# Routed attention block: one scaled copy of the codes, and the last sequence's output products moved between its last transposes

### Which function is being tuned?

```python
xn = layernorm(x)                                    # x: (32, 256, 128)
q, k, v = xn @ wq, xn @ wk, xn @ wv                  # 16 query heads, 4 key/value heads, D = 64
logits = xn @ wr                                     # 4 nodes per head and token
tk_vals, tk_idx = top_k(logits, 2)
tk_w = softmax(tk_vals)
member = one_hot(tk_idx, 4).sum(-2) > 0
pos = cumsum(member) - member                        # a token's position within its node
for n in range(4):
    qr, kr = rope(q, pos[..., n]), rope(k, pos[..., n])
    scores = (qr @ kr.T) * SCALE
    mk = member[..., n]                              # a key counts only if it belongs to node n
    scores = where(causal & mk, scores, -1e9)
    outs[n] = softmax(scores) @ v
y = sum over the token's two nodes of tk_w * outs    # a token uses its own two nodes alone
attn = y @ wo
s = xn @ Win + bin_
h = relu(s[..., None] * W1 + b1)
ffn = (einsum('btmh,mh->btm', h, W2) + b2) @ Wout + bout
return x + attn + ffn
```

### Which lines change?

The query's and the key's codes become the same tile, slot times 32768 in bf16, which ScalarE copies once for each sequence. Both sides of a pair's room are filled from it by one DMA for each head with a repeated source. A row of constants, 32768 on the query's side and -32768 on the key's, stands in rows 32 and 96 of each room, so that the product is 2^30 - 2^30 = 0 for the same node and -2^30 otherwise. Four memsets in the prologue of GpSimd write these rows, and SyncE waits for them. The semaphore `code_made` now counts one for each sequence.
For the last sequence a new function, `project_last`, does the 16 output products in seven pieces between the last transposes and products with the values.

```diff
--- before.py
+++ after.py
@@ -14,6 +14,7 @@
 M, INNER = 64, 16
 SCALE = float(D) ** -0.5
 BIG = 1.0e9
+CODE = 32768.0
 EPS = 1.0e-5
 ROUND = 12582912.0
 TURN = 6.283185
@@ -115,7 +116,7 @@
         wslot = sb("wslot", [128, 2, NB, NH, 2])
         pos_bf = sb("pos_bf", [128, NB, 2, NH], bf16)
         posT = sb("posT", [PARTS * 2 * NH, N], bf16)
-        code = sb("code", [64, 2, 2, 2 * N], bf16)
+        code = sb("code", [64, 2, 2 * N], bf16)
         code_pair = sb("code_pair", [128, 4, 2, 2 * N], bf16)
 
         whole = sb("whole", [128, 2 * N])
@@ -244,10 +245,11 @@
                 H, r = b * HP + hp, hp % 4
                 wait(sp, scores_mm, 3 * H - 9)
                 if hp == 0:
-                    sp.wait_ge(code_made, 2 * b + 2)
+                    sp.wait_ge(code_made, b + 1)
+                both = lambda t: t.rearrange("p (o j) -> p o j", o=1).broadcast_to([ND, 2, 2 * N])
                 for h in range(2):
                     head = 2 * hp + h
-                    sp.dma_start(code_pair[64 * h:64 * h + ND, r], code[ND * head:ND * head + ND, par]).then_inc(code_in[r], 16)
+                    sp.dma_start(code_pair[64 * h:64 * h + ND, r], both(code[ND * head:ND * head + ND, par])).then_inc(code_in[r], 16)
 
             def replicate(b, hp, par):
 
@@ -289,7 +291,7 @@
                     sp.dma_start(room[:, 0:seqs * N].rearrange("p (t n e) -> p t n e", t=seqs, n=NB), x_tok[:, at:at + seqs]).then_inc(landed, 16)
                     at += seqs
                 sp.dma_start(x_out[:, 0], x_tok[:, 0:1]).then_inc(x_out_in[0], 16)
-                sp.wait_ge(zeroed, 1)
+                sp.wait_ge(zeroed, 5)
                 replicate(0, 0, 0)
                 replicate(0, 1, 0)
                 place(0, 0, 0)
@@ -380,7 +382,7 @@
 
             def transpose_positions(nb):
                 pe.wait_ge(pos_made, nb + 1)
-                pe.wait_ge(code_made, 2 * nb + 2)
+                pe.wait_ge(code_made, nb + 1)
                 for part in range(PARTS):
                     for blk in range(NB):
                         last = mm(p_misc[2 * NH * part:2 * NH * part + 2 * NH, 128 * blk:128 * blk + 128],
@@ -484,6 +486,19 @@
                 if part == 2:
                     last.then_inc(out_mm, 1)
 
+            def project_last(b, par, lo, hi):
+
+                if lo == 0:
+                    pe.wait_ge(out_read, b)
+                    pe.wait_ge(relu_made, HC * b + HC)
+                if hi > HC:
+                    pe.wait_ge(yT_made, HP * b + hi - HC)
+                for n in range(lo, hi):
+                    features, weights = (hT[:, n, :], w2_out[:, n, :]) if n < HC else (yT[:, par, n - HC, :], wo_sb[:, n - HC, :])
+                    last = mm(p_misc[:, 0:256], weights, features, start=(n == 0), stop=(n == HC + HP - 1))
+                if hi == HC + HP:
+                    last.then_inc(out_mm, 1)
+
             def transpose_out(b):
                 pe.wait_ge(outT_made, b + 1)
                 for blk in range(NB):
@@ -618,19 +633,24 @@
                 mix_values(b - 1, 4, 1 - par, 10)
                 scores(b - 1, 7, 2)
                 transpose_probs(b - 1, 10, 5)
+                project_last(b - 1, 1 - par, 0, 2)
                 transpose_probs(b - 1, 11, 5)
+                project_last(b - 1, 1 - par, 2, 5)
                 mix_values(b - 1, 5, 1 - par, 12)
                 transpose_probs(b - 1, 12, 6)
+                project_last(b - 1, 1 - par, 5, 7)
                 transpose_probs(b - 1, 13, 6)
+                project_last(b - 1, 1 - par, 7, 9)
                 mix_values(b - 1, 6, 1 - par, 14)
                 transpose_probs(b - 1, 14, 7)
+                project_last(b - 1, 1 - par, 9, 12)
                 transpose_probs(b - 1, 15, 7)
+                project_last(b - 1, 1 - par, 12, 15)
                 mix_values(b - 1, 7, 1 - par, 16)
+                project_last(b - 1, 1 - par, 15, 16)
 
             body(pe, steps, prologue)
             finish(B, 0)
-            for part in range(3):
-                project_out(B - 1, (B - 1) % 2, part, False)
             transpose_out(B - 1)
 
 
@@ -669,8 +689,7 @@
                 act.wait_ge(code_mm, nb + 1)
                 for r in range(4):
                     wait(act, code_in[r], 64 * (nb - 1))
-                fn(code[:, par, 0, :], p_misc[0:64, :], ACT.Copy, scale=-1.0, bias=1.0).then_inc(code_made, 1)
-                fn(code[:, par, 1, :], p_misc[0:64, :], ACT.Copy, scale=-BIG).then_inc(code_made, 1)
+                fn(code[:, par], p_misc[0:64, :], ACT.Copy, scale=CODE).then_inc(code_made, 1)
 
             def keep_positions(nb):
 
@@ -1375,6 +1394,10 @@
 
             def prologue():
                 nc.gpsimd.memset(code_pair[:, :, :, :], 0.0).then_inc(zeroed, 1)
+                for n, (row, side, value) in enumerate(((32, 0, CODE), (96, 0, CODE), (32, 1, -CODE), (96, 1, -CODE))):
+                    pool.wait_ge(zeroed, n + 1)
+                    nc.gpsimd.memset(code_pair[row:row + 1, :, side, :], value).then_inc(zeroed, 1)
+                pool.wait_ge(zeroed, 5)
                 pool.wait_ge(weights_in, 16 * WEIGHT_LOADS)
                 halves = lambda t: t.rearrange("p (h c f) -> p h c f", c=2, f=F)
                 q_from, q_to = halves(wq_sb[:, :]), halves(wq_rot[:, :])
```

### What does the profiler show before the change?

One profiled execution on the slowest core, in us unless ns is written; L12 is line 12 of the kernel. 1 busy time (PEld: TensorE's weight loads), 2 busy tenths in 40 slices (PEclk: granted clock), 3 DMA queues, 4 the chain that ended last, 5 costly groups with the idle time before them and its releaser, 6 DMA issues.

```text
span 2448.1 us, 58963 instructions
## 1 busy us (share of the span) xinstructions
PE 2278.7 (93%) x17506; PEld 1439.6 (59%) x17506; DVE 2009.5 (82%) x5459; ACT 2236.1 (91%) x6757; POOL 1749.9 (71%) x1803
## 2 busy tenths in 40 slices
PE   3899999999999999999999999999999999999997
PEld 2465656665656655666655666656666656566555
DVE  6788888898888898888898888888888988888974
ACT  3899999999999999999999999999999999999995
POOL 3777677777778777777776777776777776787773
PEclk9999999999999999999999999999999999999998
DMA  5223232223222222233222322232322232322220
GB/s 146 68 51 70 65 70 61 66 59 70 66 67 68 61 63 68 63 70 70 55 70 61 70 69 67 56 70 64 70 62 66 58 70 67 71 64 61 62 67 14
DMA packets 85214, 161.06 MB, mean 66 GB/s; under 512 B 21441, under 2 KB 47937, under 8 KB 84897
## 3 DMA queue, kind: packets, MB, share of 16 engines
q1 hardware_dynamic: 84896, 157.30, 27.9%
HBM read 14.61 MB, written 4.19 MB: 8 GB/s over the span
## 4 chain that ended last, share of the span: by engine, by line
PE 53%; ACT 21%; DVE 11%; issue 11%; POOL 2%; DVEq 0%; ACTq 0%; POOLq 0%
PE p_sum L440 12%; PE p_alt L440 9%; PE p_pt L468 7%; PE p_pt L457 6%; PE p_qk L408 3%; PE p_misc L483 3%; ACT hT L703 3%; ACT cs L697 3%; PE p_sum L448 2%; ACT later L710 2%; PE p_qk L409 2%; ACT p_exp L727 2%; POOL scaled L1374 2%; DVE neg_max L1038 2%; ACT p_exp L725 2%
## 5 line engine op out<-in xcount | busy, mean ns | idle before, releaser
L1374 POOL TENSOR_SCALAR scaled<-exp,recip,wslot 128x128 f32<-128x128 f32 (+1 forms) x1024 | 505.5, 503 | 599.0 <-DVE recip L1046 599.0
L1356 POOL TENSOR_TENSOR prod_k<-k_sb,pair_cs 128x1024 f32<-128x1024 f32 x256 | 605.6, 2366 | 18.7 <-ACT k_sb L739 18.4
L1038 DVE TENSOR_REDUCE neg_max<-merged 128x4 f32<-128x1024 f32 (+1 forms) x512 | 473.5, 941 | 2.2
L440 PE MATMUL p_sum<-rot 64*128 64x256 f32 (+1 forms) x2048 | 416.2, 485 | 0.0
L440 PE MATMUL p_alt<-rot 64*128 64x512 f32 (+1 forms) x2048 | 414.5, 483 | 0.0
L1365 POOL TENSOR_TENSOR rot<-prod_q 128x512 f32<-128x512 f32 x256 | 326.1, 1274 | 30.9 <-PE p_sum L448 18.5
L1019 DVE TENSOR_TENSOR prod_q<-p_qk,pair_cs 128x1024 f32<-128x1024 f32 x256 | 311.2, 1216 | 38.5 <-issue 34.9
L1365 POOL TENSOR_TENSOR rot<-prod_k 128x512 f32<-128x512 f32 x256 | 326.1, 1274 | 18.3
L468 PE MATMUL p_pt<-probsT,v_sb 128*64 128x256 f32 (+1 forms) x2048 | 225.7, 342 | 88.8 <-ACT probsT L734 88.8
L457 PE MATMUL p_pt<-cst,probs 128*128 128x128 f32 x1536 | 269.1, 284 | 26.6 <-ACT yT L745 17.7
L734 ACT ACTIVATE probsT<-p_pt 128x384 f32<-128x384 f32 x512 | 246.7, 482 | 46.1 <-PE p_pt L457 45.2
(11 more groups left out here) (155 smaller groups left out, 4992.5 us busy)
## 6 DMA issues: line engine op xcount, KB each, us to landing
pair_cs<-cs SPq DMA_DIRECT2D x1024, 128.0 KB, 2.3
code_pair<-code SPq DMA_DIRECT2D x512, 8.0 KB
x_ln<-in_L_attn_x_dram SPq DMA_DIRECT2D x32, 128.0 KB, 2.3
x_out<-in_L_attn_x_dram SPq DMA_DIRECT2D x32, 128.0 KB, 2.2
out_dram<-x_out SPq DMA_DIRECT2D x32, 128.0 KB, 2.2
wq_sb<-in_L_attn_wq_dram SPq DMA_DIRECT2D x1, 512.0 KB, 3.6
wo_sb<-in_L_attn_wo_dram SPq DMA_DIRECT2D x1, 512.0 KB, 4.5
cst<-shape_constants SPq DMA_DIRECT2D x1, 384.0 KB, 3.9
```

The source lines that it names most:

```text
L440: mm(to, q, key, start=(factor is code_pair), stop=False)
L1038: nc.vector.tensor_reduce(neg_max[:, m, to], merged[:, m, cols].rearrange("p (a j) -> p a j", a=4), AX.X, ALU.max, negate=True).then_inc(m ...
L1356: tt(prod_k[:, :, :].rearrange("p c (s i) -> p c s i", s=2), k_sb[:, kv % 2].rearrange("p c (o i) -> p c o i", o=1).broadcast_to([128, 2, ...
L1374: ts(scaled[:, r, cols], exp0[:, r, cols], recip0[:, r, n:n + 1], wslot[:, par, n, g, 0:1], ALU.mult, ALU.mult).then_inc(scaled_made, 1)
```

### What were the times without the change?

| | before |
|---|---|
| time, median of 3 runs | 2451.33 us (2451.16 to 2451.7) |
| profiled execution's own time | 2449.9 us |
| span of the profiled execution | 2448.1 us |
| PE busy | 2278.7 us (93%) |
| ACT busy | 2236.1 us (91%) |
| DVE busy | 2009.5 us (82%) |
| POOL busy | 1749.9 us (71%) |
| chain that ended last | PE 53%, ACT 21%, DVE 11%, issue 11%, POOL 2% |

### Did it help?

About level: a run takes 0.28% less time than it did.

| | before | after |
|---|---|---|
| time, median of 9 runs each | 2451.39 us (2449.85 to 2452.04) | 2445.12 us (2443.88 to 2445.43) |
| span of the profiled execution | 2448.1 us | 2442.1 us |
| PE busy | 2278.7 us | 2272.2 us |
| ACT busy | 2236.1 us | 2222.0 us |
| POOL busy | 1749.9 us | 1761.8 us |

The ratio is 0.9972, 95% interval [0.9964, 0.9981]: 6.3 us faster, where 7.7 us were forecast. The time lies within the range, but the trace shows that the sum came out by luck, through errors that largely cancel.

What follows compares the result with a forecast made beforehand. The prediction took the steady part as bound by a chain changing engines within each sequence (TensorE 53%, ScalarE 21%). It summed 2451.3 - 5.7 (end) - 2 (copy) = 2443.6 us, with 80% between 2434 and 2447 us.

Steps and rivals of the forecast that it cites:

- 8.4 us leave the end: End, after the last yT: 16 output products take 8.85 us; with only one (0.45 us) still following, 8.4 us leave.
- I take 2.7 us of delay: Last sequence's gaps: 15 products put there delay what follows by 2.7 us, so the end gives 5.7 us.
- 0.8 us were forecast for that piece: Gap of 0.58 us before the last products with the values: three products of 0.45 us delay them by 0.8 us.
- this possibility: Last sequence's gaps: if the pieces keep TensorE's clock up, the transposes become quicker as well; no size given.
- lie off the path: Prologue: the four memsets, like the repeated-source DMAs, cost nothing, as GpSimd sat idle for 13.40 us behind its big memset.
- I give the copy 2 us, not 18.7: Steady part: removing a 0.585 us ScalarE copy per sequence gains 2 us of about 18.7, since ScalarE next needs the scores.
- 5.7 + 2 = 7.7 us: Whole kernel: 5.7 us gained at the end plus 2 us from the copy of the codes.

### Why was the prediction right in its total and wrong in its parts?

**The main cause of the outcome.** The kernel is 6.3 us faster because 15 of the last sequence's 16 output products no longer stand behind its last pair of heads, and because in the gaps where they now lie they keep TensorE's clock up. Four added memsets on GpSimd, which hold up VectorE at the start, take a part of that back. In the traces, whose spans differ by 6.0 us, the end gives 8.85 us and a late start takes 2.85 us. With only the last sequence's products moved the kernel took 2441.57 us, against 2451.95 us for the kernel before and 2445.12 us for the whole change. Memsets of the same four rows, put alone into the kernel before, made it 2.9 us slower (2454.36 against 2451.48 us), and the whole change without them, so without the constants of its mask, took 2441.1 us. The single copy of the codes, with its DMAs, gave nothing that can be seen.

**"8.4 us leave the end."** This was the part of the 16 output products that would no longer follow the last pair's result (`yT`). Nearly right. Between the end of ScalarE's last yT copy and its copy of their sum (outT) there were 2444.34 - 2435.46 = 8.88 us, and there are 2438.34 - 2437.55 = 0.79 us: 8.09 us less.

**"I take 2.7 us of delay" for the 15 products in the gaps.** The prediction let the products lengthen the stretch of transposes and products with the values that they were put into. This term was mis-sized, sign included. From the yT copy of the fifth of the eight pairs to that of the last it took 15.85 us before and 15.09 us after, 0.76 us less, with 15 products more in it. The products do delay what follows them: ahead of the last products with the values there are now 1.22 us and not 0.58 us from the end of the transposes, 0.64 us more, where 0.8 us were forecast for that piece. But without them the granted clock fell to 0.50 (1.2 GHz) for about 17 us. With them it stayed at 1.00 (2.4 GHz), the three transposes of a head took 0.55 us in place of 0.90, and the eight matmul instructions with a pair's values 0.87 us in place of 1.55. The prediction named this possibility and gave it no time. Filling the gaps with 15 products whose results are overwritten, and leaving the real ones behind the last yT, took 2448.7 us against 2451.48 us, with the granted clock at 1.00 throughout. It shortened the stretch from the fifth pair's yT copy to outT's copy from 25.11 to 22.79 us, although work was added, and 0.77 us of that lie ahead of the last yT copy. The clock is therefore shown as the reason that this part got shorter, not the place of the real products. Moving the real ones shortens the stretch further, to 16.26 us: of the 8.85 us, 2.32 come with the clock and 6.53 with the move. The Trainium skill, "TensorE: Matmul & The Clock Gate", Part 1, says that "the default state is throttled, and activity releases the throttle"; the trace agrees, with 0.50 in the idle-ridden end of before and 1.00 in that of after.

**The four memsets "lie off the path", since GpSimd "sat idle for 13.40 us".** This step failed: the prediction put them at nothing, and they cost 2.9 us when they alone were put into the kernel before. GpSimd had the time, but VectorE, which was on the path to the first codes, had to wait. A tensor_scalar on 128x4 elements that takes 0.17 us took 1.57 us and the next 1.82 us, each ending with a memset. The first normed sequence came 2.94 us late and the first copy of the codes 4.2 us late (25.1 against 20.9 us). The other 1.3 us lie in VectorE operations that now ran beside GpSimd's preparation of the weights and took longer: a cast 0.59 us in place of 0.23 us, and a tensor_tensor of 128x32 elements, beside a copy on GpSimd that reads SBUF, 0.63 us in place of 0.21 us. That is read from one trace; no run separates it. Without the memsets the first copy of the codes starts at 20.9 us again. The Trainium skill, "SBUF — State Buffer", section "Who interferes with whom", states the rule: VectorE and GpSimd share a pair of SBUF ports that one of them holds for a whole instruction. A tensor_scalar can enter a mode that needs the pair, while a tensor_tensor meets only a GpSimd instruction that reads SBUF, which a memset does not. The traces agree: the two stretched operations, rewritten as tensor_tensor, took 0.16 us each beside a memset, while the tensor_tensor beside GpSimd's copy was stretched. They show besides that scalar_tensor_tensor and reciprocal operations kept 0.16 and 0.18 us beside the memsets.

**"I give the copy 2 us, not 18.7."** The reason given, that ScalarE waits for the scores next, was right; 2 us was still too much. ScalarE's copy of 0.58 us in each sequence was worth nothing that can be seen: a sequence takes 74.08 us before and 74.09 us after, and the whole change without its memsets (2441.1 us) is within 0.5 us of the kernel in which only the end was changed (2441.57 us). Where the second copy had stood, ScalarE now waits longer for the scores: 0.71 us idle where it was 0.23 us.

**The sum.** Forecast: 5.7 + 2 = 7.7 us. By the traces: 8.85 from the end, nothing from the copy in the steady part, 4.2 lost at the start, and about 1.4 us of that made up early on: 8.85 - 4.2 + 1.4 is the 6.0 us of the spans. Those 1.4 us lie between the copies of the second and the third sequence's codes (72.3 to 147.7 us before, 76.2 to 150.2 us after, so 75.4 and 74.0 us). The kernel that got 15 useless products at its end shows the short distance too (73.1 to 147.2, 74.1 us), without any change to the codes, so it can't be put down to them; nor can it to the late start, as with the memsets alone put into the kernel before it stays at 75.5 us (77.5 to 153.0). What sets it stays open. So the total was near by luck: a gain at the end set 3.2 us too low stood against 2 us for the copy that didn't come and 2.85 us of delay that had been left out.

### What carries over to other kernels?

Idle time of GpSimd is not free to fill as long as VectorE is on the path: look at which VectorE operations run beside the slot, and whether they are tensor_scalar. Size a piece of work put into TensorE's gaps by the clock that the gaps cost, read from the granted clock of that stretch, and not only by its own length against the gap. Taking work off an engine that is 91% busy gave nothing here, because at that point the trace shows it waiting for another engine next.

### What did the runs show of the hardware that I had not expected?

- A GpSimd memset of one partition by 2048 bf16 elements took 1.84 us, half of the 3.51 us of the one with 128 partitions by 4096: between these two sizes its time went with the elements in a partition, not with the number of partitions. Four one-row memsets cost twice the big one.
- A held-up VectorE operation shows as a longer duration (0.17 to 1.87 us for 128x4), not as idle time, and the views of waits name no releaser for it.
- A DMA for one head's codes whose source is read twice took 0.69 us to issue (median) where the plain one took 0.60 us, without any effect on the period.
- Products that nobody reads made the kernel faster (ratio 0.9987 [0.9978, 0.9997]), since the clock stayed at 2.4 GHz to the end.
